# Attention from one set of scores with paired chunks, and gathered rows scaled on ScalarE and summed eight at a time on VectorE

## What was changed

One set of scores is left. VectorE adds the causal mask to each scored chunk, writes the sums to SBUF and takes the chunk's maximum in the same instruction (`tensor_tensor_reduce`); ScalarE takes the exponential of the whole row of a query tile in place, with the negated maximum as bias; TensorE turns the result in blocks of 128x128, up to four into one PSUM bank; ScalarE copies them to SBUF, and TensorE multiplies them with the values. In layer B the queries and keys are loaded twice, into partitions 0 to 63 and 64 to 127, and successive chunks of the scores use the two halves in turn. Layer A has one PSUM bank for scores, layer B two; each has one for the turned blocks. In the gather, ScalarE multiplies each row by its weight in place, and VectorE adds eight rows with one reduction over a strided axis, the second time with the first sum as a ninth row. The weights of the merge for both attentions are changed.

```diff
-        CHUNKS = [(t, a, min(a + 512, (t + 1) * P)) for t in range(NT - 1) for a in range(0, (t + 1) * P, 512)]
-        LAST_CHUNKS = [(0, 512), (512, 1024), (1024, N_TOK)]
-        BLOCKS = [(0, j) for j in range(4)] + [(1, j) for j in range(7)] + [None, (1, 7)]
-        NCH = len(CHUNKS)
+        TILES = [0, 1, 2, 3, 4, 5, 6, 8, 7]
+        COLS = [min((t + 1) * P, N_TOK) for t in TILES]
+        CHUNKS = [[(a, min(a + 512, w)) for a in range(0, w, 512)] for w in COLS]
+        GROUPED = [[range(j, min(j + 4, t + 1)) for j in range(0, t + 1, 4)] if t < NT - 1 else [range(NT)] for t in TILES]
 
         class HeadBuffers:
 
 
-            def __init__(self, arena, hd, k_row):
-                self.hd, self.k_row = hd, k_row
+            def __init__(self, arena, hd, score_banks, halves):
+                self.hd, self.score_banks, self.halves = hd, score_banks, halves
                 self.qT, self.kT = arena.take("qT", [P, NP]), arena.take("kT", [P, NP])
-                self.probs = arena.take("probs", [P, 3, 512])
-                self.probs_last = arena.take("probs_last", [P, 9])
-                self.part_max, self.neg_max = arena.take("part_max", [P, 8, 2]), arena.take("neg_max", [P, 8])
-                self.max_last = arena.take("max_last", [1, 3])
+                self.probs = (arena.take("probs0", [P, 1024]), arena.take("probs1", [P, N_TOK]))
+                self.turned_probs = arena.take("turned_probs", [P, 3, 512])
+                self.part_max, self.neg_max = arena.take("part_max", [P, NT, 3]), arena.take("neg_max", [P, NT])
                 self.r_sum = arena.take("r_sum", [P, 9])
 
...
+            R, hd, SB, halves = ln.base, hb.hd, hb.score_banks, hb.halves
+            TURN, OUT = R + SB * 512, R + (SB + 1) * 512
...
+                def score(p):
+
+                    t, rows = TILES[p], rows_in(p)
+                    for c, (a, b) in enumerate(CHUNKS[p]):
+                        n = first_chunk[p] + c
+                        if n >= SB:
+                            pe.wait_ge(*maxed(n - SB + 1))
+                        r, part = R + n % SB * 512, slice(n % halves * hd, (n % halves + 1) * hd)
+                        nc.tensor.matmul(psum[0:rows, r:r + b - a], qT[part, tile(t)], kT[part, a:b],
+                                         start=True, stop=True).then_inc(*scored.up())
+
+                def turn(i):
+
+                    p, js = pieces[i]
+                    pe.wait_ge(*exped(p + 1))
+                    if i >= 1:
+                        pe.wait_ge(*probs_out(i))
+                    probs, rows = hb.probs[p % 2], rows_in(p)
+                    for j in js:
+                        width = min(P, N_TOK - j * P)
+                        o = TURN + j % 4 * P if rows > 1 else TURN + j
+                        last = nc.tensor.transpose(psum[0:width, o:o + rows], probs[0:rows, tile(j)], ident[0:rows, 0:rows])
+                    last.then_inc(*probs_turned.up())
+
+                def weigh(i):
+
+                    p, js = pieces[i]
+                    t, rows = TILES[p], rows_in(p)
+                    pe.wait_ge(*probs_out(i + 1))
+                    if p == 4 and js[0] == 0:
+                        pe.wait_ge(*normed(1))
+                    turned_probs = hb.turned_probs[:, i % 3]
+                    c = OUT + (t % 4 if rows > 1 else 4) * (hd + 1)
+                    for j in js:
+                        if rows > 1:
+                            last = nc.tensor.matmul(psum[:, c:c + hd + 1], turned_probs[:, j % 4 * P:(j % 4 + 1) * P], v_of(j),
+                                                    start=(j == 0 and p in (0, 4)), stop=(j == t and p in (3, 8)))
+                        else:
+                            k = min(P, N_TOK - j * P)
+                            last = nc.tensor.matmul(psum[0:1, c:c + hd + 1], turned_probs[0:k, j:j + 1], v_of(j)[0:k],
+                                                    start=False, stop=False)
+                    last.then_inc(*weighed.up())
...
+                score(0)
...
+                for p in range(NT):
+                    if p + 1 < NT:
+                        score(p + 1)
+                    for i in range(first_group[p], first_group[p + 1]):
+                        turn(i)
+                        if i >= 1:
+                            weigh(i - 1)
+                    yield cost(p)
+                weigh(n_groups - 1)
...
+                def exponential(p):
+
+                    act.wait_ge(*neg_ready(p + 1))
+                    rows, probs = rows_in(p), hb.probs[p % 2]
+                    nc.scalar.activation(probs[0:rows, 0:COLS[p]], probs[0:rows, 0:COLS[p]], ACT.Exp,
+                                         bias=hb.neg_max[0:rows, p:p + 1]).then_inc(*exped.up())
+
+                def fetch(i):
+
+                    p, js = pieces[i]
+                    act.wait_ge(*probs_turned(i + 1))
                     if i >= 3:
                         act.wait_ge(*weighed(i - 2))
-                    lo = max(0, j * P - qb * 512)
-                    nc.scalar.activation(probs[:, i % 3, lo:512], psum[:, r + lo:r + 512], ACT.Exp,
-                                         scale=scale).then_inc(*exped.up())
-                    if i in (1, 4, 6, 8, 10):
-                        yield 1.5
+                    if rows_in(p) > 1:
+                        w = len(js) * P
+                        ins = nc.scalar.copy(hb.turned_probs[:, i % 3, 0:w], psum[:, TURN:TURN + w])
+                    else:
+                        nc.scalar.copy(hb.turned_probs[:, i % 3, 0:NT - 1], psum[:, TURN:TURN + NT - 1])
+                        ins = nc.scalar.copy(hb.turned_probs[0:1, i % 3, NT - 1:NT], psum[0:1, TURN + NT - 1:TURN + NT])
+                    ins.then_inc(*probs_out.up())
...
+                def maxima(p):
+
+                    rows, t = rows_in(p), TILES[p]
+                    if p >= 2:
+                        dve.wait_ge(*probs_turned(first_group[p - 1]))
+                    for c, (a, b) in enumerate(CHUNKS[p]):
+                        n = first_chunk[p] + c
+                        dve.wait_ge(*scored(n + 1))
+                        r = R + n % SB * 512
+                        if rows > 1 and b == COLS[p]:
+                            mask = strip[:, 512 - (b - a):512]
+                        else:
+                            mask = strip[0:rows, 0:1].broadcast_to([rows, b - a])
+                        nc.vector.tensor_tensor_reduce(
+                            hb.probs[p % 2][0:rows, a:b], psum[0:rows, r:r + b - a], mask, 1.0, LOWEST, ALU.add, ALU.max,
+                            accum_out=hb.part_max[0:rows, p, c:c + 1]).then_inc(*maxed.up())
+                    dve.wait_ge(*maxed(first_chunk[p + 1]))
+                    nc.vector.tensor_reduce(hb.neg_max[0:rows, p:p + 1], hb.part_max[0:rows, p, 0:len(CHUNKS[p])], AX.X,
+                                            ALU.max, negate=True).then_inc(*neg_ready.up())
...
+                    n = step - JOB - 1
+                    if 0 <= n < GROUPS:
+                        t, h = n // 32, n // 4 % PKH
+                        act.wait_ge(*landed[n % 8](64 * (n // 8 + 1)))
+                        for k in range(4):
+                            ins = nc.scalar.activation(row(n, k), row(n, k), ACT.Copy,
+                                                       scale=wnow[:, t % 2, h, n % 4 * 4 + k:n % 4 * 4 + k + 1])
+                        ins.then_inc(*scaled.up())
...
-                    if n >= 8:
-                        q7.wait_ge(*acc_odd(2 * (n - 7)))
-                        q7.wait_ge(*acc_even(2 * (n - 7)))
+                    if n >= 8 and n % 2 == 0:
+                        q7.wait_ge(*summed(n // 2 - 3))
...
-                        dve.wait_ge(*landed[n % 8](64 * (n // 8 + 1)))
-                        for k in range(4):
-                            rank, own = n % 4 * 4 + k, (acc_even, acc_odd)[k % 2]
-                            w = wnow[:, t % 2, h, rank:rank + 1]
-                            if n or k >= 2:
-                                dve.wait_ge(*own(2 * n + k // 2))
-                            if rank == 0 and n:
-                                dve.wait_ge(*summed(n // 4))
-                            if rank < 2:
-                                ins = nc.vector.tensor_scalar(acc[:, k % 2], row(n, k), w, None, ALU.mult)
-                            else:
-                                ins = nc.vector.scalar_tensor_tensor(acc[:, k % 2], row(n, k), w, acc[:, k % 2],
-                                                                     ALU.mult, ALU.add)
-                            ins.then_inc(*own.up())
-                        if n % 4 == 3:
+                    n = at_step - JOB - 2
+                    if 0 <= n < GROUPS and n % 2:
+                        t, h, half = n // 32, n // 4 % PKH, n // 2
...
+                        dve.wait_ge(*scaled(n + 1))
+                        if half:
```

(145 more changed lines are left out.)

117 lines of the change are left out of this document (30 added, 87 removed).

## What the kernel has to compute

```python
# layer A, 4 heads of width 16: q, k, v from projections and rotary positions
scores = einsum('bhtd,bhsd->bhts', q, k) / sqrt(16)
att = softmax(where(causal, scores, -1e30)); y = einsum('bhts,bhsd->bhtd', att, v)

# layer B, 8 heads of width 64: product keys pick 16 rows of a table for each token and head
q = (x @ Wq).reshape(b, n, 8, 64) * 64 ** -0.5
kv_scores, indices = pk(x, Wq_pk, pk_keys)             # 16 softmax weights and 16 row numbers
ind = indices + offsets[None, None, :, None]
k = einsum('bnhk,bnhkd->bnhd', kv_scores, keys_table[ind])
v = einsum('bnhk,bnhkd->bnhd', kv_scores, values_table[ind])
sim = where(causal, einsum('bihd,bjhd->bhij', q, k), neg)
out = einsum('bhij,bjhd->bhid', softmax(sim), v)
```

## Baseline

| | before |
|---|---|
| median of the runs | 15480.56 us (15446.08 to 15515.05, 2 runs) |
| the profiled execution, its span | 15525.97 us, 15524.2 us |
| TensorE (PE) matmul, weight load (PEld) busy | 11671.6 us (75%), 7396.4 us (48%) |
| VectorE (DVE) busy | 9186.3 us (59%) |
| ScalarE (ACT) busy | 2351.7 us (15%) |
| GpSimd (POOL) busy | 8124.7 us (52%) |
| mean granted TensorE clock | 0.571 of full speed |
| second scoring, smaller groups (PE): L760 last query's 1-column matmuls, L769 mask | 330.8 us, 231.1 us |
| first scoring, smaller groups (PE): L731 own tile, L739 last query, L732 mask | 483.0 us, 344.0 us, 218.1 us |
| turning the maxima (PE), L746 | 179.6 us |
| value products (PE), L790, width 65 and width 17 | 1058.6 us, 555.4 us |
| row maxima (DVE), L838 and L845 | 612.6 us, 134.4 us |
| exponentials (ACT), L829 | 563.7 us in 1152 |
| gather, other VectorE work: L1782 first products, L1792 joining the sums | 256.7 us, 151.7 us |
| a sum along a strided axis (DVE), L652: 512 elements to 64 | 1024 ns each |
| POOL's idle time before gathers | 2297.0 us issue, 2236.3 us for the sums of L1784, 1937.4 us for the row numbers |

### One profiled run, no edit

One profiled execution on the slowest core, in us unless ns is written; L12 is line 12 of the kernel. 1 busy time (PEld: TensorE's weight loads), 2 busy tenths in 40 slices (PEclk: granted clock), 3 DMA queues, 4 the chain that ended last, 5 costly groups with the idle time before them and its releaser, 6 DMA issues. The chain is left out here.

```text
span 15524.2 us, 132309 instructions
## 1 busy us (share of the span) xinstructions
PE 11671.6 (75%) x38112; PEld 7396.4 (48%) x38112; DVE 9186.3 (59%) x32346; ACT 2351.7 (15%) x3515; POOL 8124.7 (52%) x8204
## 2 busy tenths in 40 slices
PE   6864566988679876899669886798768986665596
PEld 3433333555346543555445553565435654443364
DVE  2156675656765575755856566655756558666413
ACT  0110011111211121111211121111111112100111
POOL 0017774665456553665546554665546655577500
PEclk6565565555755566555765557555665557555555
DMA  0011212211212112221122112111122111222100
GB/s 16 3 31 55 59 54 61 56 54 49 57 48 56 55 40 53 59 56 49 39 60 58 51 50 53 54 53 55 40 56 57 53 50 38 67 69 63 45 14 9
DMA packets 706310, 754.57 MB, mean 49 GB/s; under 512 B 493858, under 2 KB 538883, under 8 KB 705492
## 3 DMA queue, kind: packets, MB, share of 16 engines
q0 software_dynamic: 262400, 537.92, 12.1%
q1 hardware_dynamic: 443126, 207.67, 5.4%
HBM read 654.53 MB, written 90.49 MB: 48 GB/s over the span
## 5 line engine op out<-in xcount | busy, mean ns | idle before, releaser
L1660 POOL DMA_INDIRECT rows<-in_k_table,gidx x8192 | 8115.9, 991 | 6476.6 <-issue 2297.0
L1784 DVE SCALAR_TENSOR_TENSOR acc<-rows,wnow,acc 128x128 f32<-128x128 f32 x7168 | 2060.3, 346 | 665.4 <-DMA rows<-in_k_table,gidx 348.8
L727 PE MATMUL psum<-kT,qT 64*128 64x512 f32 (+7 forms) x1920 | 1380.4, 841 | 155.6 <-DVE part_max L838 155.6
L772 PE MATMUL psum<-qT,kT 65*128 65x512 f32 (+7 forms) x1920 | 1423.9, 844 | 0.6
L838 DVE TENSOR_REDUCE part_max<-psum 128x1 f32<-128x512 f32 (+3 forms) x1152 | 612.6, 553 | 1236.8 <-PE psum L732 728.7
L790 PEld LDWEIGHTS psum<-v_h,probs 128*128 128x128 f32 x4608 | 1086.9, 322 | 403.0 <-issue 326.4
L414 PE MATMUL psum<-front_xT,w 64*85 64x512 f32 (+1 forms) x1536 | 1044.9, 848 | 310.9 <-DVE hid L1297 111.7
L829 ACT ACTIVATE probs<-psum 128x512 f32<-128x512 f32 (+3 forms) x1152 | 563.7, 491 | 3565.3 <-PE psum L772 3283.3
L790 PE MATMUL psum<-v_h,probs 128*128 128x65 f32 x4608 | 1058.6, 397 | 58.2 <-ACT probs L829 35.3
L861 DVE RECIPROCAL r_sum<-psum 128x4 f32<-128x4 f32 x192 | 34.8, 181 | 1418.7 <-PE psum L790 1418.7
L414 PEld LDWEIGHTS psum<-front_xT,w 64*85 64x85 f32 x1536 | 355.7, 251 | 1022.7 <-issue 717.1
(11 more groups left out here) (470 smaller groups left out, 17263.9 us busy)
## 6 DMA issues: line engine op xcount, KB each, us to landing
rows<-in_k_table,gidx POOLq DMA_INDIRECT x8192, 2.5
dram_kv<-kv_tile SPq DMA_DIRECT2D x64, 512.0 KB
dram_qpk<-qpkT SPq DMA_DIRECT2D x32, 576.0 KB
qt<-dram_qpk SPq DMA_DIRECT2D x72, 256.0 KB, 3.9
dram_y<-y_h SPq DMA_DIRECT2D x64, 288.0 KB
y_all<-dram_y SPq DMA_DIRECT2D x8, 2304.0 KB, 10.7
series<-in_x SPq DMA_DIRECT2D x16, 1024.0 KB, 9.2
dram_q<-q_all SPq DMA_DIRECT2D x8, 2048.0 KB
```

Source lines behind the costliest of these rows:

```text
L727: last = nc.tensor.matmul(psum[:, r:r + min(b, own) - a], qT[0:hd, tile(t)], kT[0:hd, a:min(b, own)], start=True, stop=True)
L772: last = nc.tensor.matmul(psum[:, r + lo - first:r + 512], kT[0:K, tile(j)], qT[0:K, lo:first + 512], start=True, stop=True)
L1660: nc.gpsimd.indirect_dma_start(out=row(n, k), out_offset=None, in_=io["k_table"], in_offset=bass.IndirectOffsetOnAxis(ap=gidx[:, t % 2, h, ...
L1784: ins = nc.vector.scalar_tensor_tensor(acc[:, k % 2], row(n, k), w, acc[:, k % 2], ALU.mult, ALU.add)
```

## Timing with the edit

Run time went down by 3.1%.

The changed kernel took 14992.16 us (median of 14987.91 and 14996.41 us) against 15480.56 us before: a ratio of 0.9685 with a 95% interval of 0.9591 to 0.9778, 3.1% faster. The prediction was 14500 us with a range of 13700 to 15500 us: the time lies in the range, but only 488 us of the forecast 980 us were gained. The profiled execution has a span of 14986.1 us.

The account below looks back on a forecast made before the run. TensorE was taken to bound the six passes with three lanes. From 15480 us, 1150 us there and 130 us in passes with one lane came off, 300 us of new waits were added: 14500 us, range 13700 to 15500 us.

Parts of the forecast that it names:

- The bound: In the six passes with three lanes, TensorE sets the time, busy 8692 of 10814 us, its waits holding up all lanes.
- three quarters of what it saves: Of 1540 us saved on TensorE, about 1150 us lie in the six passes with three lanes.
- GpSimd's floor: In passes with the gather and one other lane: 0.99 us per gather and 0.3 us issue, 1.3 ms for 1,024.
- The removed groups: On TensorE: second scoring, last query and mask, first mask and turned maxima go, together 2940 us.
- turned blocks put at 1715 us: Added on TensorE in 96 calls: 36 full blocks each at 418 ns, 1445 us, and nine of one row, perhaps 270 us.
- the pairing at 310 us: Paired halves in layer B's scores on TensorE save at most 620 us, of which half, 310 us, was counted.
- The passes with one lane: Passes with one lane alone give about 130 us more.
- The new waits: TensorE waits for VectorE and ScalarE at 13 pieces in 96 calls, estimated 0.25 us each, costing 300 us.
- VectorE and ScalarE: VectorE stays about level, losing 2470 us of multiply-adds for 2230 us of strided sums; ScalarE gains 2.5 ms, far from full.
- The feared way to a slower kernel: ScalarE's lateness stops the other lanes, 230 us more in each of six full passes, ending at 15900 us; slower 0.13.
- The passes with the gather and one other lane: TensorE is busy only about half the time, POOL sets the pace, and the change leaves these passes as they are.

## Looking back

### Why the prediction was wrong on the size of the gain

**The main cause.** The forecast gain was 980 us, and 488 us came, because the changed merge weights let the two other lanes run out of work early in the merged order. In each of the six passes with three lanes the gather was then left alone for the last 98 to 99 us (8 us before the change), while ahead of that the same work stood on fewer gathers, and GpSimd waited 308 us for free row buffers. With the two lanes stretched to their old lengths by two constants, and nothing else altered, such a pass fell from 1750 to 1668 us, the waits for buffers from 308 to 220 us, and the kernel from 14992 to 14502 us. The idle end is not the cost by itself: with only the front lane stretched it was at most 22 us long, and a pass lost only 22 us.

**The step that failed.** The prediction put the order of the merged work at nothing, although the diff lowers two of the merge's weights; it never costed them. That term measured 490 us, about the 492 us by which the gain fell short. The lanes' own costs, added up, would have shown it: 1438 and 1237 units beside the gather lane's 1583, where there had been 1531 and 1465.

**The bound was wrong too.** The prediction said that TensorE bounds the passes with three lanes, so that three quarters of what it saves come off them. TensorE saved more than was forecast there (8692 to 7224 us, 1468 us; forecast 1150 us), but these passes gave 316 us instead of 1150 - 300 = 850 us. A pass consists of GpSimd's own 1439 us (gathers, their issue, and the wait for the first row numbers) and its waits for row buffers, 308 us, where there had been 371 us. The prediction used GpSimd's floor only for the passes with two lanes; it stands in all passes with a gather, and over the two kernels and the six variants measured it moved by 20 us while the waits on top of it moved by 150 us. TensorE counts as far as its delays reach those waits: with the pairing of chunks undone it was busy 325 us longer in the six passes, and they grew by 184 us. Less work on it is no gain by itself: with the back lane alone stretched it was busy 7057 us, 167 us less than in the changed kernel, and a pass was about 1 us shorter; with both stretched it was busy 7076 us, and a pass was 82 us shorter.

**Luck.** With both lanes stretched the kernel took 14502 us, the forecast's 14500 us. That does not bear the sum out: in the passes with three lanes TensorE was then busy 1616 us less than before the change and 806 us came off, half of it, where the sum had 1150 us less 300 us. More was saved than forecast, and a smaller share of it counted.

The Trainium skill, Perfetto Trace Analysis, section Optimization Strategy, says that a kernel whose most contended engine changes over time may gain from interleaving its regimes. The trace agrees: in one pass TensorE was busy 182 of 219 us in the third eighth and 85 of 219 us in the last; with the lanes stretched it was busy 121 to 172 of 208 us in every eighth, and the kernel took 490 us less.

**The sum's terms.** The removed groups were added up to 2940 us, the turned blocks put at 1715 us and the pairing at 310 us. The turned blocks took 1073 us: 418 ns is the mean of one turning, from its start to its modelled end, and neighbours overlap; busy time over count, 121.7 us / 512 = 238 ns, was the right price. The pairing, undone, gave TensorE 10138 - 9673 = 465 us more busy time and cost the kernel 233 us. With these two put right the sum would be 2940 - 1073 + 465 = 2332 us, yet TensorE fell by 11672 - 9674 = 1998 us. Different groups overlap as well: before the change the busy times of all of TensorE's matmul groups add up to 12772 us, in 11672 us of busy time. So the 2940 us were in part counted twice. The passes with one lane gained 59 us and 195 us, 254 us in all, not 130 us; some 20 us of that are not sure, as the last pass took 713 to 722 us, not 699 us, in four other runs with the same work in it.

**The new waits** were foreseen in kind and put at 300 us. TensorE's idle time is 594 us at the scores (519 us of it for the maxima) and 519 us at the turned blocks, together 1113 us. Before, both scorings had 156 + 60 + 33 + 38 = 287 us and the turning of the maxima, which is gone, 425 us, together 712 us. So 400 us were added, 0.32 us for each of the 1,248 pieces; the forecast's 0.25 us came from no row. How much of it reached the end was not measured by itself.

**VectorE and ScalarE** came out near the forecast: VectorE, said to stay about level, went from 9186 to 8950 us (its strided sums, put at 2230 us, took 2048 us), ScalarE from 2352 to 5238 us, of which 2575 us are the products, put at 2.5 ms. The feared way to a slower kernel, ScalarE's lateness stopping the other lanes (15900 us), did not come. The gather's new form by itself was neutral (15514 us beside 15494 us for the kernel before, ratio 1.0007 with an interval of 0.9994 to 1.002); the changed kernel with the old form took 14910 us, 82 us less by the medians, too little to be told apart from the result's interval.

**The passes with the gather and one other lane** were forecast unchanged: the second stayed at 1420 us, the ninth went from 1395 to 1428 us.

**What stays open.** Stretching the front lane alone took 22 us off a pass, the back lane alone 1 us, both 82 us. That the effects do not add up follows the waits for buffers (277, 308 and 220 us), but no run shows which instructions hold the buffers in each case. In the one pass of the changed kernel that was cut in eighths, the longest waits (84 us) fall where VectorE is busy 187 of 218 us and TensorE 129 us. Other weights were not tried, nor the kernel before with weights of its own changed.

### What to carry to other kernels

Where several streams of work are merged into one order for each engine, a change that makes one of them cheaper also changes where the others end: add up the lanes' costs before and after, and look for a stretch at the end in which one engine runs alone. Write a pass as the time of the engine that no change makes shorter (here GpSimd) plus its waits, and count a saving on another engine only as far as it can shorten those waits. Price pipelined instructions by busy time over count, not by the mean duration of one, and do not expect overlapping groups to add up.

### What the runs showed of the hardware

Two matmuls on different halves of the partitions ran side by side. In the last pass of the changed kernel a pair of chunks of 512 and 512 columns on the two halves, in a later head a chunk of 512 columns by itself, and then a pair of 512 and 256 columns took (start, us; each of these matmuls stands in the trace twice, so a chunk is x2 and a pair x4):

```profile
14382.48 2.08 PE L725 MATMUL psum<-kT,qT 64*128 64x512 f32 x4
...
14454.39 2.07 PE L725 MATMUL psum<-kT,qT 64*128 64x512 f32 x2
...
14462.19 2.07 PE L725 MATMUL psum<-kT,qT 64*128 64x512 f32 x4
```

With all chunks on one half, the chunk of 512 columns, the pair of 512 and 256 and the pair of 512 and 512 took:

```profile
14602.02 2.07 PE L725 MATMUL psum<-kT,qT 64*128 64x512 f32 x2
...
14610.25 2.93 PE L725 MATMUL psum<-kT,qT 64*128 64x512 f32 x4
...
14633.68 3.78 PE L725 MATMUL psum<-kT,qT 64*128 64x512 f32 x4
```

The granted clock was 0.50 at all six places, the 1.2 GHz level. On two halves the second chunk of a pair adds at most 0.01 us; on one half 256 columns add 0.86 us and 512 add 1.71 us.

The Trainium skill, TensorEngine Tiling (Array Packing), section Theoretical Speedup, gives up to 2x where the contracted dimension is at most 64. The trace agrees: 3.78 us against 2.08 us for the pair of 512 columns is 1.8x.

VectorE's sums over a strided axis cost more per element than contiguous ones: 1024 elements with neighbours 512 bytes apart took 1891 ns, 1.85 ns each, while a contiguous sum of 800 elements in the same kernel took 986 ns, 1.23 ns each. The two differ in the number of results too (128 and 16). With that held, 128 strided elements more cost 2108 - 1891 = 217 ns, 1.70 ns each, and 504 contiguous elements more cost 750 - 225 = 525 ns, 1.04 ns each:

```profile
L1731 DVE TENSOR_REDUCE gidf<-sim 128x16 f32<-128x800 f32 x576 | 567.9, 986 | 19.6
...
L498 DVE TENSOR_REDUCE back_stat<-h_old 128x9 f32<-128x576 f32 x32 | 24.0, 750 | 12.3 <-PEq L204 9.8
...
L596 DVE TENSOR_REDUCE back_rt_s<-back_rt 128x9 f32<-128x72 f32 x16 | 3.6, 225 | 8.3 <-ACT back_rt L583 8.3
```

The mask, the copy to SBUF and the maximum in one instruction took 543 ns in the mean of 1,440, and a second instruction of 80 ns reads out the maximum. The plain maxima of the same chunks had taken 553 ns (1,152 of them) and 496 ns (288), 542 ns in the mean, so on VectorE mask and copy came for the price of the readout. At 128x512 alone both forms take 687 ns.
